# A four-layer network on one core: the attention layers' projections moved into the norm, their biases shared with ScalarE, and the stacks' load and the rows' sends placed anew

**Profiler page.** The page is one execution under the profiler, slowest core; times in us unless marked ns, Lnnn a source line. Parts: engine busy times, 40 slices in busy tenths (PEclk is TensorE's granted clock), DMA queues, the critical chain, the costliest instruction groups (busy, mean ns, idle before and its releaser), DMA issues.

```text
span 994.6 us, 17966 instructions
## 1 busy us (share of the span) xinstructions
PE 749.7 (75%) x6120; PEld 502.7 (51%) x6121; DVE 637.9 (64%) x1100; ACT 436.9 (44%) x955; POOL 310.2 (31%) x454
## 2 busy tenths in 40 slices
PE   4778777544269998999977448986915799999984
PEld 3446544333137996555546235873613655555432
DVE  3622466775955444888854763337496888888588
ACT  3312332151007574776765151635515037777653
POOL 2412344633840002555201284157602111111011
PEclk9889999855759999999985588987656869999998
DMA  9944000000661221333150012521700742221001
GB/s 337 332 144 142 22 16 13 13 17 18 232 174 43 85 61 38 85 82 81 44 118 1 14 38 77 149 73 47 198 0 16 228 110 69 59 57 39 2 1 43
DMA packets 73459, 82.45 MB, mean 83 GB/s; under 512 B 11200, under 2 KB 57024, under 8 KB 73152
## 3 DMA queue, kind: packets, MB, share of 16 engines
q1 hardware_dynamic: 65888, 64.22, 22.5%
q0 software_dynamic: 7520, 17.58, 6.1%
HBM read 47.30 MB, written 34.08 MB: 82 GB/s over the span
## 4 chain that ended last, share of the span: by engine, by line
PE 57%; DVE 24%; ACT 7%; issue 5%; DMA 3%; POOL 2%; SPq 1%; ACTq 0%; DVEq 0%; POOLq 0%
PE banks L1393 8%; PE banks L1346 6%; PE banks L1318 5%; PE banks L1723 4%; PE banks L1730 3%; PE banks L628 2%; PE banks L891 2%; PE banks L1323 2%; PE banks L373 2%; PE banks L2235 2%; PE banks L1368 2%; PE banks L1857 2%; PE banks L1864 2%; PE banks L2030 2%; DVE arena L1921 1%
## 5 line engine op out<-in xcount | busy, mean ns | idle before, releaser
L1509 DVE TENSOR_REDUCE arena<-banks 128x1 f32<-128x384 f32 (+3 forms) x352 | 205.8, 637 | 52.2 <-PE banks L1326 48.8
L1603 ACT ACTIVATE arena<-banks 128x512 f32<-128x512 f32 x320 | 176.6, 598 | 82.2 <-PE banks L1368 72.7
L1318 PE MATMUL banks<-arena 56*128 56x384 bf16 (+3 forms) x512 | 133.5, 326 | 27.3 <-DMA arena<-k_rows 26.1
L1346 PE MATMUL banks<-arena 56*128 56x384 bf16 (+3 forms) x512 | 120.4, 305 | 9.1 <-ACT arena L1603 6.4
L804 POOL DMA_INDIRECT rows_in<-xn,slots x80 | 85.2, 1065 | 77.5 <-DVE slots L756 38.0
L1323 PE MATMUL banks<-masks 64*128 64x128 bf16 (+2 forms) x352 | 91.8, 261 | 0.0
L1393 PE MATMUL banks<-arena 128*18 128x512 f32 (+3 forms) x1024 | 88.5, 441 | 0.0
L815 POOL DMA_INDIRECT arena<-rows_out,slots x80 | 79.8, 998 | 23.4 <-issue 21.6
L1368 PE MATMUL banks<-masks 64*128 64x256 bf16 (+1 forms) x320 | 79.9, 250 | 0.0
L1346 PEld LDWEIGHTS banks<-arena 56*128 56x128 bf16 x512 | 41.9, 94 | 67.6 <-ACT arena L1603 51.1
L1326 PE MATMUL banks<-masks 64*128 64x64 bf16 (+2 forms) x352 | 74.9, 213 | 0.0
(11 more groups left out here) (292 smaller groups left out, 1664.8 us busy)
## 6 DMA issues: line engine op xcount, KB each, us to landing
arena<-q_rows SPq DMA_DIRECT2D x32, 224.0 KB
arena<-k_rows SPq DMA_DIRECT2D x32, 224.0 KB
rows_out<-arena POOLq DMA_DIRECT2D x22, 256.0 KB, 2.7
arena<-in_L_ffn_W SPq DMA_DIRECT2D x16, 256.0 KB, 3.2
rows_in<-zeros SPq DMA_DIRECT2D x1, 3072.0 KB, 18.2
q_rows<-arena SPq DMA_DIRECT2D x8, 384.0 KB, 2.4
k_rows<-arena SPq DMA_DIRECT2D x8, 384.0 KB, 3.6
arena<-rows_in SPq DMA_DIRECT2D x12, 256.0 KB, 3.2
```

Source lines behind the costliest of these rows:

```text
L1318: pe.matmul(banks[:, bank, g * length:(g + 1) * length], stack_q[rows_at, h, qt * P:(qt + 1) * P], stack_k[rows_at, h, 0:length], start=(g ...
L1346: pe.matmul(banks[:, bank, col:col + SEQ - kt * P], stack_k[rows_at, h, kt * P:(kt + 1) * P], stack_q[rows_at, h, kt * P:SEQ], start=start ...
L1509: dve.tensor_reduce(neg_max[:, st.t % 2, first:first + heads, qt], banks[:, bank, 0:heads * length].rearrange("p (g l) -> p g l", g=heads) ...
L1603: act.activation(to, scores, ACT.Exp).then_inc(at_exp, 1)
```

**Starting point.**

| what | value |
|---|---|
| time, median of 3 runs | 998.14 us (996.64 to 998.21) |
| the profiled execution | 996.25 us, span 994.6 us |
| busy share of the span: PE, DVE, ACT, POOL | 75%, 64%, 44%, 31% |
| shares of the chain that ended last: PE, DVE, ACT | 57%, 24%, 7% |
| layer 1: routing on VectorE starts, ends | 227.34, 240.22 us |
| layer 1: evacuations of q and of k, each | 0.74, 0.61 us on the chain |
| layer 1: projections end on VectorE | 272.67 us |
| layer 1: first score product of the attention | 282.94 us |
| layer 1: last of the 32 sends starts | 283.2 us |
| layer 3: first score product of the attention | 795.23 us |

**Computes.**

```python
def _L1_attn_ref(query, key, value, in_proj_weight, out_proj_weight):
    projected = jnp.einsum('bte,fe->btf', query, in_proj_weight)
    packed = projected.reshape(B, T, 3, H, D).transpose(0, 3, 2, 1, 4)
    q, k, v = (packed[:, :, 0], packed[:, :, 1], packed[:, :, 2])
    q = q / jnp.sqrt(jnp.asarray(D, dtype=q.dtype))
    attention = jnp.einsum('bhtd,bhkd->bhtk', q, k)
    ...
    activation = jax.nn.softmax(attention, axis=-1)
    x = jnp.einsum('bhtk,bhkd->bhtd', activation, v)
    ...
    out = jnp.einsum('bte,fe->btf', x, out_proj_weight)
    return out
```

**Modification.** The projection of batch 0 moves into the norm, between the third and the fourth transpose. In layer 1 its bias and split run on VectorE ahead of the routing, the other batches' behind it. The projections read `xnT` directly, without the copy to `xb1`; biases of q and k are added by ScalarE for batches 1 to 3, that of v by VectorE. The attention's weights are asked for two batches earlier. The stacks' load stands behind the second batch's stores in both layers. Of the 32 sends of layer 1, 18 stand ahead of the attention, 5 behind the splitting of the maxima in step 1 and 9 behind that in step 2. In layer 3 the logits stand among the projections, and the products of the experts' weights move ahead into the last pass of layer 2's recurrence, into banks 6 and 7.

```diff
@@
             if layer > 0:
                 scale(BATCH - 1)
             copy_turned(BATCH - 2)
-            if layer == 3:
-                act.wait_ge(xnT_ready, first + 1)
-                act.activation(xb1, xnT[:, 0:SEQ], ACT.Copy).then_inc(at_x_copied, 1)
             copy_turned(BATCH - 1)
         def norm_gpsimd(pool, layer):
@@
             if layer == 0:
                 pe.wait_ge(routers_loaded, 16 * 5)
-            for b in range(BATCH):
-                turn(b)
-                if b > 0 and layer < 3:
-                    logits(b - 1)
-            if layer < 3:
+            if layer % 2 == 0:
+                for b in range(BATCH):
+                    turn(b)
+                    if b > 0:
+                        logits(b - 1)
                 logits(BATCH - 1)
+                return
+            run = layer // 2
+            turn(0)
+            turn(1)
+            logits(0)
+            turn(2)
+            project_batch_tensor(pe, run, 0)
+            turn(3)
+            if run == 0:
+                for b in range(1, BATCH):
+                    logits(b)
+            else:
+                project_batch_tensor(pe, run, 1)
+                logits(1)
+                project_batch_tensor(pe, run, 2)
+                logits(2)
+                logits(3)
+                project_batch_tensor(pe, run, 3)
@@
         prob_at = at.at
         prob = at("prob", [P, 4, 1280])
         oT = Region(prob_at, LATE)("oT", [P, 2, SEQ])
-        xb1 = loop_a("xb1", [P, SEQ])
-        qk = loop_a("qk", [P, 2, SEQ])
+        qk_two = loop_a("qk", [P, 2, 2, SEQ])
+        q_bias_scaled = loop_a("q_bias_scaled", [P, 1])
         parts = loop_a("parts", [P, 2, 2, 3, SEQ], BF16)
         o_tok = squares
         masks = sb("masks", [P, MASK_W], BF16)
@@
             return slice(first, first + 2 * PER_CHANNEL + 1, PER_CHANNEL)
         at_weights = sem("at_weights")
-        at_x_copied = sem("at_x_copied")
+        at_qk = sem("at_qk")
         at_projected = sem("at_projected")
         at_biased = sem("at_biased")
         at_parts = sem("at_parts")
@@
             yield from first_steps(run)
             yield from later_steps(eng, run)
+        CENTRED = (2, 2)
         def project_sync(sp, run):
             layer = 2 * run + 1
-            sp.wait_ge(norm_centered, BATCH * layer + 4)
+            sp.wait_ge(norm_centered, BATCH * layer + CENTRED[run])
             sp.dma_start(wqkv, a[f"wqkv{layer}"]).then_inc(at_weights, 16)
             sp.dma_start(wout, a[f"wout{layer}"]).then_inc(at_weights, 16)
             sp.dma_start(qk_bias, a[f"qk_bias{layer}"]).then_inc(at_weights, 16)
@@
                         source = parts[:, n, 0, 0:times, :] if w == 0 else \
                             bcast(parts[:, n, 1, k_part, :].unsqueeze(1), (P, times, SEQ))
                         sp.dma_start(to, source).then_inc(at_rows_stored[n], 16)
-                if run == 1 and b == 2:
+                if b == 1:
                     first_stacks_sync(sp, run)
         def stack_loader(sp):
@@
             B0 = BATCH * run
             pool.wait_ge(at_stacks_set, 3 * run + 3)
-            pool.wait_ge(at_biased, B0 + BATCH + 2)
+            pool.wait_ge(at_biased, B0 + BATCH)
             for slot in range(4):
                 values_of(pool, 0, slot)
-        def attend_gpsimd(pool, run, steps, fetches):
+        def attend_gpsimd(pool, run, steps, transfers, counts):
             OWN = 4
             for t in steps:
@@
                 if 3 <= t < GROUPS - 1:
                     pool.wait_ge(at_values, st.count(t - 2, 1))
                     values_of(pool, (t - 3) // 4 + 1, (t - 3) % 4)
-                for _ in range(3 if 1 <= t < GROUPS else 0):
-                    next(fetches, None)
-        def project_tensor(pe, run):
-            pe.wait_ge(at_weights, 80 * (run + 1))
-            with pe.Fori(2 * run, 2 * run + 2) as i:
-                for m in range(2):
-                    b = 2 * i + m
-                    pe.wait_ge(at_x_copied, b + 1)
-                    if m == 1 and run == 0:
-                        pe.wait_ge(route_read, 1)
-                    pe.wait_ge(at_biased, b + 1)
-                    for n in range(2):
-                        pe.matmul(banks[:, 3 * m + n, :], wqkv[:, n, :], xb1, start=True, stop=True)
-                    for t in range(BT):
-                        ins = pe.matmul(banks[:, 3 * m + 2, t * P:(t + 1) * P], xb1[:, t * P:(t + 1) * P], wqkv[:, 2, :],
-                                        start=True, stop=True)
-                    ins.then_inc(at_projected, 1)
+                for _ in range(counts[t]):
+                    next(transfers)
+        PROJECT_BANKS = (((5, 6, 7), (0, 1, 2), (3, 4, 7), (0, 1, 2)), ((5, 6, 7), (0, 1, 2), (3, 5, 7), (0, 1, 2)))
+        def project_batch_tensor(pe, run, b):
+            B0 = BATCH * run
+            if b == 0:
+                pe.wait_ge(at_weights, 80 * (run + 1))
+            pe.wait_ge(xnT_ready, 8 * run + 4 + (BATCH if b in (1, 2) else b + 1))
+            if run == 1 and b == 0:
+                pe.wait_ge(f3_w3, 2)
+            if run == 0 and b == 1:
+                pe.wait_ge(route_read, 1)
+            if b >= 2:
+                pe.wait_ge(at_biased, B0 + b - 1)
+            if b == 3:
+                pe.wait_ge(at_qk, 3 * run + 1)
+            q, k, v = PROJECT_BANKS[run][b]
+            for n, bank in enumerate((q, k)):
+                pe.matmul(banks[:, bank, :], wqkv[:, n, :], xnT[:, b * SEQ:(b + 1) * SEQ], start=True, stop=True)
+            for t in range(BT):
+                ins = pe.matmul(banks[:, v, t * P:(t + 1) * P], xnT[:, b * SEQ + t * P:b * SEQ + (t + 1) * P], wqkv[:, 2, :],
+                                start=True, stop=True)
+            ins.then_inc(at_projected, 1)
         def attend_tensor(pe, run, steps):
@@
             project_out(2)
             project_out(3)
-        def project_vector(dve, step, run):
+        def project_batch_vector(dve, step, run, b):
             B0 = BATCH * run
-            dve.wait_ge(at_weights, 80 * (run + 1))
-            if run == 0:
-                dve.sem_inc(at_biased, 2)
-                for n in range(2):
-                    dve.sem_inc(at_rows_stored[n], STORES)
-            with step.loop_from(2 * run, 2, 8) as i:
-                for n in range(2):
-                    b = 2 * i + n
-                    dve.wait_ge(at_projected, b + 1)
-                    dve.tensor_scalar(qk[:, 0, :], banks[:, 3 * n, :], qk_bias[:, 0:1], float(D1) ** -0.5, ALU.add, ALU.mult)
-                    dve.tensor_scalar(qk[:, 1, :], banks[:, 3 * n + 1, :], qk_bias[:, 1:2], None, ALU.add)
-                    dve.tensor_tensor(v_all[:, bass.ds((b - B0) * BT, BT), :],
-                                      banks[:, 3 * n + 2, :].rearrange("p (t d) -> p t d", d=D),
-                                      bcast(v_bias.unsqueeze(1), (P, BT, D)), ALU.add).then_inc(at_biased, 1)
-                    dve.wait_ge(at_biased, b + 3)
-                    dve.wait_ge(at_rows_stored[n], STORES * i + STORES)
-                    part = parts[:, n, :, :, :]
-                    step(dve.tensor_copy(part[:, :, 0, :], qk))
-                    step(dve.tensor_tensor(qk, qk, part[:, :, 0, :], ALU.subtract))
-                    step(dve.tensor_copy(part[:, :, 1, :], qk))
-                    step(dve.tensor_tensor(qk, qk, part[:, :, 1, :], ALU.subtract))
-                    dve.tensor_copy(part[:, :, 2, :], qk).then_inc(at_parts, 1)
-                    dve.wait_ge(at_parts, b + 1)
+            q, k, v = PROJECT_BANKS[run][b]
+            qk = qk_two[:, b % 2, :, :]
+            if b == 0:
+                dve.wait_ge(at_weights, 80 * (run + 1))
+                if run == 0:
+                    for n in range(2):
+                        dve.sem_inc(at_rows_stored[n], STORES)
+                step(dve.tensor_scalar(q_bias_scaled, qk_bias[:, 0:1], float(D1) ** -0.5, None, ALU.mult))
+            dve.wait_ge(at_projected, B0 + b + 1)
+            if b == 0:
+                step(dve.tensor_scalar(qk[:, 0, :], banks[:, q, :], qk_bias[:, 0:1], float(D1) ** -0.5, ALU.add, ALU.mult))
+                step(dve.tensor_scalar(qk[:, 1, :], banks[:, k, :], qk_bias[:, 1:2], None, ALU.add))
+            dve.tensor_tensor(v_all[:, b * BT:(b + 1) * BT, :], banks[:, v, :].rearrange("p (t d) -> p t d", d=D),
+                              bcast(v_bias.unsqueeze(1), (P, BT, D)), ALU.add).then_inc(at_biased, 1)
+            if b > 0:
+                dve.wait_ge(at_qk, 3 * run + b)
+            dve.wait_ge(at_rows_stored[b % 2], STORES * (2 * run + b // 2 + 1))
+            part = parts[:, b % 2, :, :, :]
+            step(dve.tensor_copy(part[:, :, 0, :], qk))
+            step(dve.tensor_tensor(qk, qk, part[:, :, 0, :], ALU.subtract))
+            step(dve.tensor_copy(part[:, :, 1, :], qk))
+            step(dve.tensor_tensor(qk, qk, part[:, :, 1, :], ALU.subtract))
```

(59 more changed lines are left out.)

**Outcome.** Run time went down by 1.6%.

The changed kernel takes 980.13 us (median, 979.25 to 982.23) against 997.39 us for the kernel before in the same comparison: the ratio is 0.9836, with a 95% interval of 0.9808 to 0.9864, or some 17 us saved. The profiled execution took 982.23 us with a span of 980.5 us.

A forecast was written before the change was run, and what follows sets the result against it. The prediction took VectorE's chain of waits to bound both attention layers, with GpSimd's 32 sends then setting layer 1's experts. It summed 998.1 - 8 (layer 3) - 3 (layer 1) = 987 us, range 979 to 993.

The forecast's parts named there:

- about 8 us in layer 3: Layer 3: VectorE ends its batches near 786.5 us, the attention starts near 787, about 8 us gained, all on the path.
- about 3 us in layer 1: Layer 1: some 20 us gained ahead of the attention shrink to about 3 us, as the experts need all 32 sends.
- The price of 5.35 us for a batch: Layer 3, VectorE: 7 us for batch 0 and 5.35 us for each other batch.
- the share given to the moved logits and weight products: Layer 3: 6.96 us of logits on TensorE hold the first score product to 795.2; logits and weight products leave this stretch.
- the attention would start some 20 us earlier: Layer 1: projections end near 262 us instead of 272.7, and the attention starts near 262 instead of 282.9.
- the end of the sends at 298 us: Layer 1, GpSimd: sends start near 245 us and end near 298, rows back near 304, experts start near 306.
- The four copies of the values: Layer 1, GpSimd: the values' four copies stand between the sends and take 4 us.
- The sends were priced at 1.44 us each: Layer 1, GpSimd: the 32 sends issue 1.44 us apart on average in the kernel before, 1.27 at best.
- The two splits of the maxima: Layer 1, GpSimd: two splits of the maxima stand between the sends and take 3.5 us.
- sends at the best pace: Layer 1, GpSimd: sends 1.27 us apart, named with the range of 979 to 993 us.
- the strongest case against: Layer 1: sends cut by waits for maxima end after 310, experts near 317, about 1,001 us; slower given 0.03.
- 6 us of delay to the routing: Layer 1, VectorE: batch 0 ahead delays the routing by about 6 us, to 233.6 instead of 227.3.

**Why the prediction was right in direction and too small in size.**

- **The outcome.** The forecast was 987 us from 998.1, as the sum of about 8 us in layer 3 and about 3 us in layer 1. Measured were 980.13 us against 997.39. Between the two profiled executions, which differ by 14.1 us, the stretch of layer 3 (from the end of layer 2 to the first score product) shrank by 8.24 us and that of layer 1 (from VectorE's last product of layer 0's gate to the experts' first product) by 10.59 us; the rest of the span took 4.7 us more.

- **The main cause.** The attention starts earlier in both layers (at 263.38 us and not 282.94 in layer 1, 46.10 us and not 54.34 behind the end of layer 2 in layer 3), and in layer 1 GpSimd's 32 sends run beside it. In layer 1 it is above all the place of the stacks' load, behind the second batch, together with the sends in three parts: with the load alone put back behind the last batch the experts started 8.6 us later and the kernel took 990.5 us; with the sends alone put back into one block ahead of the attention the experts started 7.0 us later and the kernel took 985.6 us. In layer 3 it is that VectorE's bias and split work ends earlier, to which ScalarE's taking over six of the eight evacuations of q and k gives 3.85 us. With the biases alone put back on VectorE in both layers the kernel took 987.0 us and the experts of layer 1 started 1.3 us later. All are against 980.13 us, and the starts are counted from the beginning of the stretch. The parts do not add up: 8.6 and 7.0 us together exceed the 10.6 us of the stretch.

- **Layer 3, right in size.** The prediction let VectorE end its four batches some 6 us earlier and took off the wait for the logits behind it. The trace shows VectorE starting 0.9 us earlier (counted from the end of layer 2; 1.3 were forecast), taking 22.9 us instead of 27.9, and no more wait of 2.4 us for the logits: 8.2 us with the rounding. The price of 5.35 us for a batch without its two evacuations did not follow from its rows, which give 5.59 (6.94 less 0.74 and 0.61); the trace has 5.2 to 5.6. With the biases back on VectorE 3.85 us returned in this stretch. The other 4.4 us were not taken apart: the projections without the copy of the input, the first batch in the norm and the weights asked for earlier were not undone one by one. The step that failed here is the share given to the moved logits and weight products: with both put back between the projections and the attention the kernel still took 980.5 us. Once the projections run early, TensorE has 11.5 us to spare there, and the logits, put back, take 3.64 us (granted clock 0.98) instead of 6.96 (0.50), and end ahead of VectorE's last cast.

- **Layer 1, the mechanism right and its gain mis-sized.** The prediction said that the attention would start some 20 us earlier, and that the 32 sends would then set the experts' start. Both held: the first score product went from 282.94 to 263.38 us, and the chain now runs from the last send at 293.10 us through a landing of 2.74 us and a load of 3.07 us to the experts at 301.25 us. It put the end of the sends at 298 us and the experts at 306; they came at 294.1 and 301.25, although this execution came to layer 1 2.9 us later than that of before. Counted from there the experts came 7.6 us earlier than forecast, and this is the term of the sum that was too small. It goes by parts:
  - The four copies of the values were priced at 4 us and took 1.0: 3.0 us. The 4.01 us belong to layer 3 of the kernel before, where VectorE casts and subtracts at the same time. The row of layer 1 stood in the same trace, with 1.01 us, as here, beside VectorE's reductions out of PSUM (both rows stand below).
  - The sends were priced at 1.44 us each, the mean of the kernel before, where the 32 took 45.5 us. They took 43.5 us (26.3 for the first 18, 6.1 for five, 11.1 for nine), 1.36 each: 2.0 us. Those behind VectorE's splitting go at 1.26, and six sends took longer than 1.05 us where nine did.
  - The two splits of the maxima were priced at 3.5 us and took 2.9: 0.6 us.
  - The sends started 1.2 us earlier than forecast, as the first batch delayed the routing by 5.15 us and not by some 6; and from the end of the sends to the experts it took 7.2 us and not 8: 2.0 us together.

The copies of the values in the kernel before, in layer 1 and in layer 3 (timeline of GpSimd):

```profile
284.14 1.01 POOL L1236 COPY arena<-arena 128x128 f32<-128x128 f32 x4
...
787.86 4.01 POOL L1236 COPY arena<-arena 128x128 f32<-128x128 f32 x4 [28.64 <-DVE arena L1484]
```

- **Near the edge of the range.** The range went down to 979 us for sends at the best pace. The 980.13 us did not come about that way: the sends went at 1.36 us, the copies gave more than the sends, and the rest of the span went the other way. That all of it together stayed within the range is in part luck.

- **What the strongest case against had feared.** The strongest case against the change was that the waits for the maxima would cut up the sends and push the experts to 317 us. That happened only where the stacks were late: with their load behind the last batch GpSimd waited 9.62 us with 14 sends left, and the experts started at 308.83 us. With the change GpSimd came to each split after the maxima, and did not wait.

- **Batch 0 ahead of the routing.** The prediction counted 6 us of delay to the routing; against the kernel before it was 5.15 us. With batch 0 behind the routing and 22, 5 and 5 sends (ahead of the attention, in its step 1 and in its step 2) the kernel took 976.1 us, 4 us less than with the change; with the same place of batch 0 and the 18, 5 and 9 sends of the change, 981.4 us. In the first, GpSimd starts to send 4.6 us earlier than with the change and fills the time until the maxima with sends; in the second it starts as early but waits 4.29 us, and the last send starts at 293.67 us, against 293.10 with the change. In layer 1 this part of the change brings nothing, and with another division of the sends it costs 4 us. Whether 22, 5 and 5 would also serve with batch 0 ahead of the routing was not run.

- **What stays open.** The changed kernel's profiled execution came to layer 1 2.9 us later than the one of before, in code that the change does not touch; the six profiled variants came 1.4 to 2.5 us later than it. With one profile of the kernel before, whose runs spread from 993.1 to 1003.1 us, it cannot be told whether this is chance. Behind the first score product of layer 3 the changed kernel took 1.48 us longer; VectorE waits 2.45 us in the third step where it waited 0.81, and TensorE waits 1.86 us there for a DMA (`arena<-arena` in the timeline), which it did not do before. What made the transfer late was not separated. And differences of a few microseconds between single traces are uncertain: from the experts' first product of layer 1 to the end of layer 2 the eight traces took 428.7 to 433.7 us, in no order that follows from what the runs changed. The sends in one block cost 7.0 us at the experts, 3.5 us at the end of layer 2 and 5.5 us between the medians.

**What to carry to other kernels.**

When a stage is freed on one engine, work out the whole queue of the engine that comes next: its start, every item that stands in it, and each wait that cuts it. Here the place of 14 sends among the steps was worth 5.5 us, and with the first batch behind the routing another division of the sends was worth 5.3, with no work removed. A duration is taken from a row with the same neighbours: the same copies took 1.01 us beside one kind of VectorE work and 4.01 beside another. And a part of a change that looked necessary (the logits moved away) can be idle once another part has given its engine room, so each part is undone alone before it is credited.

**What the runs showed of the hardware.**

Sends issued by GpSimd were held up by most of VectorE's casts from f32 to bf16 within SBUF that fell into them. A send takes 0.96 us; of the 32 in the kernel before eight took longer than 1.2 us, and six of these took 1.68 or 1.69. In the timeline of the kernel before, one of these stands beside the cast like this:

```profile
264.26 1.68 POOL L804 DMA_INDIRECT rows_in<-xn,slots  x1 [0.30 <-issue]
...
265.13 0.69 DVE L1495 CAST arena<-arena 128x1024 bf16<-128x1024 f32 x1
```

and in the changed kernel:

```profile
261.74 1.68 POOL L816 DMA_INDIRECT rows_in<-xn,slots  x1 [0.30 <-issue]
...
262.61 0.69 DVE L1511 CAST arena<-arena 128x1024 bf16<-128x1024 f32 x1
```

Both sends end 0.12 us behind the cast (265.94 and 265.82; 263.42 and 263.30), and those that start at 257.03 and 271.10 us before and at 257.08 and 263.73 us after end 0.12 to 0.13 us behind one. The Trainium skill, "SBUF — State Buffer", section "A bandwidth-pool intuition that's wrong (but worth ruling out)", describes such a stall: GpSimd can't write a DMA's descriptors while a VectorE operation holds the port pair that they share, and goes on about 115 ns behind its end. The 0.12 to 0.13 us agree. Not every cast did this: the send from 246.33 to 247.29 us before, and the one from 248.03 to 249.00 us after, were not stretched, though a cast began in them at 247.08 and at 248.77 us. VectorE's f32 subtractions with two inputs in SBUF did not stretch a send (one that ran from 247.59 to 248.60 us beside a subtraction from 247.81 to 249.04 took 1.01 us); beside VectorE's splitting, made of subtractions and casts, the four copies of the values took 4.01 us (2.99 us in layer 3 after the change), and beside reductions out of PSUM 1.01. That the lock is what stretched these copies was not isolated.

TensorE's granted clock cost the start of a stage. With the change, where TensorE had been idle for 7.04 us ahead of the experts, their first 16 matmuls took 3.77 us, with a granted clock of 0.51 between 301 and 305 us. With all sends put back ahead of the attention, where TensorE came out of the attention, they took 2.05 us, with 1.00 between 307 and 311 us. The other runs agree: behind 5.3 to 8.7 us of idle time 3.77 or 3.78 us, behind 0.27 us 2.05. The two levels are 2.4 and 1.2 GHz, full speed and half of it; the 32 logit products of layer 3 took 6.96 us in one place (0.50) and 3.64 in the other (0.98).
